# Graph attention, batch 0: scores by small products of their own, with the order of the first stretch rewritten

## The chip, the cores and the metric

One NeuronCore of a Trainium2 chip runs the kernel. The metric is the device time of one launch in microseconds; less is better. Four engines work side by side in order of their own programs and meet at semaphores: TensorE (PE; its weight loads are shown apart as PEld), VectorE (DVE), ScalarE (ACT) and GpSimd (POOL). SyncE (SP) issues every DMA.

## What is computed

For 8 batches of 1024 nodes with 128 features (`x`) and an integer adjacency of 1024 x 1024 per batch:

```
h   = max(layernorm(x), 0)
Wh  = h @ W.T
si, sj = Wh @ a1, Wh @ a2
e   = leaky_relu(si[:, None] + sj[None, :], slope 0.2)
att = softmax(where(adj > 0, e, -9e15), over j)
out = x + elu(att @ Wh)
```

All is float32.

## The kernel before, in words

A batch has 8 tiles of 128 nodes. The adjacency arrives already turned (sources j on the partitions, targets i along the row). The exponential of a leaky sum is written with factors, so that the weight of an edge is, up to a shift, the larger of a row `g` (exp of 0.8 si, the same on all partitions) and a column `q` (exp of -0.8 sj), cut off by a marking of the edges, and what belongs to the source alone, exp(sj - m), is multiplied into the source's row of Wh. Softmax's sum comes as a 129th column of ones.

For each batch the steps are:

- VectorE takes row statistics of x (L438, `row_statistics`), GpSimd the reciprocal deviation (L243), VectorE normalises in two halves of four tiles (L454, `normalise`).
- TensorE transposes the normalised rows in two halves (`fill_hT`, L682); ScalarE drains them with a Relu and a row sum (`drain_hT`, L300) to `hT`, and spreads the sum (`widen_hsum`, L305).
- TensorE multiplies each tile of hT with `u` of 130 columns: two score columns, then the 128 of W (`fill_wh`, L693), in three banks of 3, 3 and 2 tiles; ScalarE drains them to `wh` (`drain_wh`, L315).
- VectorE takes the maximum of sj per partition (L464, and L465 the largest score for a check at the end), TensorE transposes it (`fill_m`, L702; L700 in front of it is the product for the column sums), VectorE takes the maximum over nodes, the shift `minus_m` (`score_shift`, L470). ScalarE makes `b_col` with it (`exp_shifted`, L332), GpSimd multiplies it into `v` (`scale_rows`, L248).
- ScalarE makes `g_col` and `q_col` (`exp_factors`, L326 and L327), TensorE turns g into a row (`fill_g`, L709).
- ScalarE marks edges from the adjacency, two source tiles at a time (`mark_edges`, L338; for batch 0's first tiles L363 and L367). VectorE makes the weights of a source tile from row, column and marks (`edge_weights`, L481; L489 for the two halves of the first).
- TensorE adds the source tile to all 8 target tiles (`sum_source`, and `product`, L717), eight products of 129 columns per source. The last two sources follow in `finish_tiles`.
- VectorE copies the sums out (L499), takes the reciprocal (L505), GpSimd divides (L254), ScalarE and VectorE apply elu, GpSimd adds x (L260), SyncE stores.

A float32 product is two records of a weight load and a matmul in the profile, a transpose one. There are eight PSUM banks: three of sums (`acc`), two for the row of g, three for preparation (`prep`). The preparation of batch n + 1 is woven into the sources of batch n by hand: TensorE's order stands in L771 to L801, ScalarE's in L354 to L390, VectorE's in L511 to L580, GpSimd's in L272 to L284. There is no planner; each engine runs in its written order and waits at semaphores, among them:

- `sum_source` waits for the weights of its source tile, and at the first of a batch for v and for the copied sums of the batch before;
- `fill_g(n)` waits for the factors and until all weights of the batch before are made;
- `fill_wh(n, i)` waits for the drained halves of hT.

SyncE issues x, then adjacency chunks of 1 MB (two source tiles). The slots hold two batches, so a chunk of batch n + 2 is issued when the chunk of batch n in its slot has been marked (L194). Filler matmuls on zeros (`warm`, L757) stand in the first stretch: 12 before the weights arrive, 3 and 2 around the first transposes, and 4 behind `fill_g(0)`.

The order of VectorE in the first stretch, as an example of the hand-written ones:

```
score_maxima(0)
score_shift(0)
first_edge_weights()
edge_weights(0, 1)
dve.wait_ge(rstd_ready, 3)
xn_free(1)
normalise(1, 0)
edge_weights(0, 2)
normalise(1, 1)
```

Of the kernel before, what the change touches and what calls it, by code (L numbers as in the profile page):

```python
# [9 lines left out]
ALU = mybir.AluOpType  # L10
ACT = mybir.ActivationFunctionType
AX = mybir.AxisListType


def graph_attention_kernel(nc, x, adj, adj_turned, params, out):
    BATCHES, P, TILES, D = x.shape
    N = TILES * P
# [27 lines left out]
    with ctx:  # L45
# [3 lines left out]
        def sem(name):  # L49
            return ctx.enter_context(nc.semaphore(name))  # L50
# [54 lines left out]
        factors_ready, b_ready = sem("factors_ready"), sem("b_ready")  # L105
        g_filled, v_ready = sem("g_filled"), sem("v_ready")
        g_head_filled, head_weighted = sem("g_head_filled"), sem("head_weighted")
        head_marked, adj_head_loaded = sem("head_marked"), sem("adj_head_loaded")
        edges_ready, weighted, weights_read = sem("edges_ready"), sem("weighted"), sem("weights_read")
        num_summed, num_copied, rden_ready = sem("num_summed"), sem("num_copied"), sem("rden_ready")  # L110
# [71 lines left out]
        def bank_of(i, n):  # L182
            if n == LAST and i == TILES - 1:
                return prep[1][:, 0:NW]
            return acc[i // 3][:, (i % 3) * NW:(i % 3 + 1) * NW]

        @block.sync
        def _(sp):
# [50 lines left out]
        @block.gpsimd  # L239
        def _(pool):  # L240
            def reciprocal_deviation(t0, t1, count):
                pool.wait_ge(var_ready, count)
                nc.gpsimd.tensor_tensor(rstd[:, t0:t1], var[:, t0:t1], neg_half[:, t0:t1], ALU.pow  # L243
                                        ).then_inc(rstd_ready, 1)

            def scale_rows(n, t0=0, t1=TILES):
                pool.wait_ge(b_ready, n + 1)
                nc.gpsimd.tensor_tensor(v[:, n % 2, t0:t1], wh[:, n % 2, t0:t1, 2:2 + NW],  # L248
                                        b_col[:, t0:t1].unsqueeze(2).to_broadcast([P, t1 - t0, NW]),
                                        ALU.mult).then_inc(v_ready, 1)  # L250

            def divide(n):
                pool.wait_ge(rden_ready, n + 1)
                nc.gpsimd.tensor_tensor(tiles(y[:, :]), num[:, :, 0:D], spread(rden[:, :], TILES),  # L254
                                        ALU.mult).then_inc(y_ready, 1)

            def residual(n):
                pool.wait_ge(elu_ready, n + 1)
                wait(pool, stored, 16 * n)
                nc.gpsimd.tensor_tensor(res[:, :], ey[:, :], xs[:, n], ALU.add).then_inc(res_ready, 1)  # L260

            nc.gpsimd.memset(ident[:, :], 0.0).then_inc(zeroed, 1)
            nc.gpsimd.memset(ones[:, :], 1.0)
            nc.gpsimd.memset(neg_half[:, :], -0.5).then_inc(consts_ready, 1)
            nc.gpsimd.memset(wh[:, :, :, UW:UW + 1], 1.0).then_inc(consts_ready, 1)
            nc.gpsimd.memset(tiny_row[:, :, D:D + 1], TINY * N).then_inc(consts_ready, 1)
            pool.wait_ge(zeroed, 1)
            nc.gpsimd.affine_select(out=ident[:, :], in_=ident[:, :], compare_op=ALU.not_equal, fill=1.0,
                                    base=0, pattern=[[-1, P]], channel_multiplier=1).then_inc(ident_ready, 1)
            pool.wait_ge(consts_ready, CONSTANTS)  # L270
            reciprocal_deviation(0, HT, 1)
            reciprocal_deviation(HT, TILES, 2)  # L272
            reciprocal_deviation(0, TILES, 3)
            scale_rows(0, 0, 2)
            scale_rows(0, 2, TILES)
            for n in range(BATCHES):
                if n > 0:
                    divide(n - 1)
                if n + 2 < BATCHES:
                    reciprocal_deviation(0, TILES, n + 4)  # L280
                if n + 1 < BATCHES:
                    scale_rows(n + 1)
                if n > 0:
                    residual(n - 1)  # L284
            t0, t1 = LAST_GROUPS[1]
            cols = slice(t0 * D, t1 * D)
            pool.wait_ge(last_pos, 2)
            nc.gpsimd.tensor_tensor(y[:, cols], y[:, cols], x_of(LAST, t0, t1), ALU.add).then_inc(last_z_pool, 1)

            def general_batch(n):  # L290
                pool.wait_ge(gen_var, n + 1)
                nc.gpsimd.tensor_tensor(rstd[:, :], var[:, :], neg_half[:, :], ALU.pow).then_inc(gen_rstd, 1)

            general_path(pool, general_batch, None)

        @block.scalar
        def _(act):
# [56 lines left out]
            drain_hT(0, 0)  # L354
            drain_hT(0, 1)
            widen_hsum(0)
            for i in range(len(WH_FILLS)):
                drain_wh(0, i)
            exp_factors(0)
            act.wait_ge(adj_head_loaded, 16)  # L360
            for half in range(2):
                cols = slice(half * HN, (half + 1) * HN)
                nc.scalar.activation(edges[:, 0, cols], adj_cols[:, 0, 0, cols], ACT.Relu, scale=LARGE  # L363
                                     ).then_inc(head_marked, 1)
            exp_shifted(0)
            act.wait_ge(adj_loaded[0], 16)
            nc.scalar.activation(edges[:, 1], adj_cols[:, 0, 1], ACT.Relu, scale=LARGE).then_inc(edges_ready, 1)  # L367
            mark_edges(0, 1)
            drain_sum(0)
            mark_edges(0, 2)  # L370
            mark_edges(0, 3)
# [62 lines left out]
        def _(dve):  # L434
# [27 lines left out]
            def score_maxima(n):  # L462
                dve.wait_ge(wh_ready, n + 1)
                nc.vector.tensor_reduce(sjmax[:, :], wh[:, n % 2, :, 1], AX.X, ALU.max).then_inc(sjmax_ready, 1)  # L464
                nc.vector.tensor_reduce(smax[:, n:n + 1], wh[:, n % 2, :, 0:2], AX.XY, ALU.max, apply_absolute_value=True  # L465
                                        ).then_inc(smax_found, 1)

# [54 lines left out]
            dve.wait_ge(rstd_ready, 2)  # L522
            normalise(0, 1)
            row_statistics(1)
            score_maxima(0)
            score_shift(0)
            first_edge_weights()
            edge_weights(0, 1)
            dve.wait_ge(rstd_ready, 3)
            xn_free(1)  # L530
            normalise(1, 0)
            edge_weights(0, 2)
            normalise(1, 1)
            edge_weights(0, 3)
            edge_weights(0, 4)
            row_statistics(2)
            edge_weights(0, 5)
            score_maxima(1)
            edge_weights(0, 6)
            score_shift(1)  # L540
            edge_weights(0, 7)
            dve.wait_ge(rstd_ready, 4)
            xn_free(2)
            normalise(2, 0)
            for n in range(1, BATCHES):
                edge_weights(n, 0)
                edge_weights(n, 1)
                if n == 1:
                    normalise(2, 1)
# [127 lines left out]
        def _(pe):  # L677
# [8 lines left out]
            def fill_wh(n, i):  # L686
# [7 lines left out]
                                            start=True, stop=True)  # L694
                last.then_inc(prep_filled, 1)

            def fill_m(n):
                pe.wait_ge(drained, DRAINS * n + 3)
                pe.wait_ge(hsum_ready, n + 1)
                nc.tensor.matmul(prep[2][:, P:P + UW], hsum_wide[:, :], u[:, :], start=True, stop=True)  # L700
                pe.wait_ge(sjmax_ready, n + 1)
                nc.tensor.transpose(prep[2][:, 0:P], sjmax[:, 0:1].to_broadcast([P, P]),  # L702
                                    ident[:, :]).then_inc(m_filled, 1)
# [16 lines left out]
            def sum_source(n, jt):  # L720
                if n == 0 and jt == 0:
                    pe.wait_ge(head_weighted, 1)
                else:
                    pe.wait_ge(weighted, TILES * n + jt + 1)
                if n == 0 and jt in (0, 2):
                    pe.wait_ge(v_ready, 1 + jt // 2)
                elif jt == 0:
                    pe.wait_ge(v_ready, n + 2)
                for i in range(TILES):
                    if n == 0 and jt == 0 and i == HT:  # L730
# [36 lines left out]
            warm(2)  # L767
            fill_hT(0, 1)
            pe.wait_ge(u_ready, 1)
            for i in range(len(WH_FILLS)):  # L770
                fill_wh(0, i)  # L771
            fill_m(0)
            fill_g(0)
            warm(4)
            for n in range(LAST):
                if n > 0:
                    fill_hT(n + 1, 0)
                    fill_hT(n + 1, 1)
                sum_source(n, 0)
                sum_source(n, 1)  # L780
                if n == 0:
                    sum_source(n, 2)
                    fill_hT(n + 1, 0)
                    fill_hT(n + 1, 1)
                    sum_source(n, 3)
                for i in range(len(WH_FILLS)):
                    fill_wh(n + 1, i)
                if n > 0:
                    sum_source(n, 2)
                    sum_source(n, 3)  # L790
                    fill_m(n + 1)
                sum_source(n, 4)
                if n == 0:
                    fill_m(n + 1)
                sum_source(n, 5)
                fill_g(n + 1)
                finish_tiles(n)
# [65 lines left out]
```

## Time and profile before

| | |
|---|---|
| median of 3 runs | 165.36 us (165.1 to 165.55) |
| the profiled execution | 165.9 us, its span 164.0 us |
| TensorE matmuls busy | 154.4 us, 94% of the span |
| VectorE, ScalarE, GpSimd busy | 138.2 (84%), 108.2 (66%), 60.7 (37%) us |
| share of TensorE in the chain that ended last | 91% |
| moved by DMA | 42.32 MB, mean 258 GB/s |

The profile is of one execution. Busy time is the time in which an engine had an instruction of its own in work; register, branch and semaphore instructions are not in it. A bracket behind a row gives the idle time of the engine just ahead of it and what ended that. Weight loads overlap with matmuls and with each other, so the distance from start to start is what a record costs, not its length. The chain that ended last is followed back from the last instruction to what released each step.

### The profile page before, as it was taken

To read this page: it belongs to the slowest core of one execution; us is meant where nothing else is said; L and a number is where in the kernel's file an instruction comes from. 1 tells how busy PE (TensorE), PEld (TensorE's weight loads), DVE (VectorE), ACT (ScalarE), POOL (GpSimd) and SP (SyncE) were. 2 spreads that over 40 slices of the span, in tenths; PEclk is the share of its full clock that TensorE was granted. 3 is DMA by queue.
4 is the path that set the end of the run, shared out by engine and by line. 5 is a ranking of instruction groups with operands and counts; after the bars stand their busy time and mean duration, and the time that the engine had idled before them with its cause. 6 is when DMAs were issued, how large, how long until landed. Compare 5 with 4: busy or idle time off the path is not lost.

```text
span 164.0 us, 3386 instructions
## 1 busy us (share of the span) xinstructions
PE 154.4 (94%) x1349; PEld 152.9 (93%) x1349; DVE 138.2 (84%) x253; ACT 108.2 (66%) x158; POOL 60.7 (37%) x43
## 2 busy tenths in 40 slices
PE   7989999999999999999999999999999999999900
PEld 7979999999999999999999999999999999999900
DVE  1849978999989988999889988999889448997880
ACT  3189869869958499449948598549949866050350
POOL 2435030453462606371453516280454026312220
PEclk9999999999999999999999999999999999999985
DMA  5999999999999994499709992599311000300321
GB/s 164 316 412 425 425 422 416 418 418 420 428 412 367 421 420 184 143 401 420 318 6 342 416 418 110 178 402 424 152 56 76 0 0 2 132 0 0 134 93 41
DMA packets 7794, 42.32 MB, mean 258 GB/s; under 512 B 864, under 2 KB 1504, under 8 KB 3808
## 3 DMA queue, kind: packets, MB, share of 16 engines
q1 hardware_dynamic: 7776, 42.08, 64.5%
q8 instruction: 12, 0.20, 0.5%
q14 instruction: 6, 0.05, 0.1%
HBM read 37.88 MB, written 4.19 MB: 257 GB/s over the span
## 4 chain that ended last, share of the span: by engine, by line
PE 91%; DVE 4%; ACT 2%; issue 1%; DVEq 0%
PE acc L717 67%; PE prep L693 8%; PE prep L682 4%; PE acc L757 4%; PE g_row L709 4%; DVE xn L609 1%; PE prep L700 1%; DVE num L589 1%; DVE hT L595 1%; PE prep L702 1%; DVE y L602 1%; ACT y L397 1%; PE prep L717 1%; ACT wh L315 1%; DVE rden L593 0%
## 5 line engine op out<-in xcount | busy, mean ns | idle before, releaser
L717 PE MATMUL acc<-v,weights 128*128 128x129 f32 x1008 | 118.6, 275 | 0.0
L717 PEld LDWEIGHTS acc<-v,weights 128*128 128x128 f32 x1008 | 115.4, 192 | 0.5 <-issue 0.2
L481 DVE SCALAR_TENSOR_TENSOR weights<-g_row,q_col,edges 128x1024 f32<-128x1024 f32 x63 | 78.1, 1273 | 4.1 <-PE g_row L709 4.0
L338 ACT ACTIVATE edges<-adj_cols 128x2048 bf16<-128x2048 int32 x31 | 59.0, 1907 | 24.4 <-DVE weights L481 22.4
L248 POOL TENSOR_TENSOR v<-wh,b_col 128x1032 f32<-128x1032 f32 (+2 forms) x9 | 15.4, 1720 | 40.4 <-ACT b_col L332 40.4
L254 POOL TENSOR_TENSOR y<-num,rden 128x1024 f32<-128x1024 f32 x7 | 13.3, 1896 | 23.6 <-DVE rden L505 23.6
L260 POOL TENSOR_TENSOR res<-ey,xs 128x1024 f32<-128x1024 f32 x7 | 16.5, 2356 | 14.0 <-DVE ey L509 14.0
L243 POOL TENSOR_TENSOR rstd<-var,neg_half 128x8 f32<-128x8 f32 (+1 forms) x9 | 13.5, 1503 | 14.6 <-DVE var L443 14.2
L454 DVE SCALAR_TENSOR_TENSOR xn<-xs,stats,rstd 128x128 f32<-128x128 f32 x64 | 18.0, 340 | 0.3 <-POOL rstd L243 0.3
L693 PE MATMUL prep<-w_all,hT 128*128 128x130 f32 x128 | 15.9, 276 | 0.1
L693 PEld LDWEIGHTS prep<-w_all,hT 128*128 128x128 f32 x128 | 15.0, 191 | 0.4 <-ACT hT L300 0.3
L438 DVE BATCH_NORM_STATS2 stats<-xs 128x6 f32<-128x256 f32 x32 | 11.3, 415 | 2.5 <-DMA xs<-in_x 2.5
L300 ACT ACTIVATE hT<-prep 128x512 f32<-128x512 f32 x16 | 9.3, 586 | 6.1 <-PE prep L682 6.1
L343 ACT ACTIVATE ey<-y 128x1024 f32<-128x1024 f32 x7 | 7.3, 1043 | 6.0 <-POOL y L254 6.0
L315 ACT ACTIVATE wh<-prep 128x390 f32<-128x390 f32 (+1 forms) x24 | 9.7, 454 | 1.9 <-PE prep L693 1.7
L499 DVE TENSOR_TENSOR num<-acc,tiny_row 128x387 f32<-128x387 f32 (+1 forms) x21 | 10.0, 509 | 0.1
L682 PE MATMUL prep<-ident,xn 128*128 128x128 f32 x64 | 8.6, 274 | 0.0
L757 PE MATMUL acc<-idle 128*128 128x128 f32 x42 | 7.6, 348 | 1.1 <-DVE idle L511 1.1
L509 DVE SCALAR_TENSOR_TENSOR ey<-ey,y 128x1024 f32<-128x1024 f32 x7 | 8.5, 1213 | 0.0
L709 PE MATMUL g_row<-ident,g_col 128*128 128x128 f32 x64 | 8.4, 274 | 0.0
L470 DVE TENSOR_REDUCE minus_m<-prep 128x1 f32<-128x128 f32 x8 | 2.3, 291 | 6.8 <-PE prep L702 6.8
L757 PEld LDWEIGHTS acc<-idle 128*128 128x128 f32 x42 | 7.1, 259 | 1.1 <-DVE idle L511 1.1
(52 smaller groups left out, 78.8 us busy)
## 6 DMA issues: line engine op xcount, KB each, us to landing
adj_cols<-in_adj_turned SPq DMA_DIRECT2D x31, 1024.0 KB, 13.0
xs<-in_x SPq DMA_DIRECT2D x7, 512.0 KB, 5.8
out<-res SPq DMA_DIRECT2D x7, 512.0 KB, 3.0
adj_cols<-in_adj_turned SPq DMA_DIRECT2D x2, 512.0 KB, 6.6
xs<-in_x SPq DMA_DIRECT2D x2, 256.0 KB, 2.9
out<-xn SPq DMA_DIRECT2D x2, 192.0 KB, 3.1
w_all<-in_params SPq DMA_DIRECT2D x1, 129.0 KB, 3.7
out<-xn SPq DMA_DIRECT2D x2, 64.0 KB, 3.8
```

The source lines that it names most:

```text
L243: nc.gpsimd.tensor_tensor(rstd[:, t0:t1], var[:, t0:t1], neg_half[:, t0:t1], ALU.pow).then_inc(rstd_ready, 1)
L248: nc.gpsimd.tensor_tensor(v[:, n % 2, t0:t1], wh[:, n % 2, t0:t1, 2:2 + NW], b_col[:, t0:t1].unsqueeze(2).to_broadcast([P, t1 - t0, NW]), ...
L254: nc.gpsimd.tensor_tensor(tiles(y[:, :]), num[:, :, 0:D], spread(rden[:, :], TILES), ALU.mult).then_inc(y_ready, 1)
L260: nc.gpsimd.tensor_tensor(res[:, :], ey[:, :], xs[:, n], ALU.add).then_inc(res_ready, 1)
L338: nc.scalar.activation(edges[:, 2 * c:2 * c + 2], adj_cols[:, slot], ACT.Relu, scale=LARGE).then_inc(edges_ready, 1)
L454: done = nc.vector.scalar_tensor_tensor(xn[:, t * D:(t + 1) * D], x_of(n, t, t + 1), stats[:, n % 2, t, 1:2], rstd[:, t:t + 1].to_broadcas ...
L481: nc.vector.scalar_tensor_tensor(weights[:, jt], g_row[:, :], q_col[:, n % 2, jt:jt + 1], edges[:, jt], ALU.max, ALU.min).then_inc(weighte ...
L682: last = nc.tensor.transpose(prep[half][:, t * P:(t + 1) * P], xn[:, (half * HT + t) * D:(half * HT + t + 1) * D], ident[:, :])
L693: last = nc.tensor.matmul(bank[:, (t - t0) * UW:(t - t0 + 1) * UW], hT[:, t * P:(t + 1) * P], u[:, :], start=True, stop=True)
L709: last = nc.tensor.transpose(g_row[:, t * P:(t + 1) * P], g_col[:, t:t + 1].to_broadcast([P, P]), ident[:, :])
L717: return nc.tensor.matmul(bank_of(i, n), weights[:, jt, i * P:(i + 1) * P], v[:, n % 2, jt], start=jt == 0 and (i % 3 == 0 or alone), stop ...
L757: last = nc.tensor.matmul(acc[1][:, 0:P], idle[:, :], idle[:, :], start=True, stop=True)
```

## The change

In batch 0, sixteen score columns are made by eight products of hT with the first two columns of u, into the third bank of sums (`first_scores`), four for each half of hT; the first bank of the projection stands between them. The factors, the score maximum and b_col read this bank in PSUM instead of the drained wh, and ScalarE's exponentials wait for VectorE's maximum, since both read that bank. The two other banks of the projection are multiplied behind the row of g, and drained behind the marking of tiles 2 and 3. The four filler products are gone. GpSimd makes v in parts of 3 and 5 tiles instead of 2 and 6. VectorE makes four weightings ahead of batch 1's normalisation; batch 0's check of the largest score moves behind the fifth. TensorE runs sources 0 to 3, then batch 1's transposes, source 4, batch 1's projection, source 5, the row of g and then the shift. VectorE's shift of batch 1 comes behind the first weighting of batch 1. Batches 2 to 7 keep their order.

```
+        first_scores = acc[2][:, 0:2 * TILES].rearrange("p (t c) -> p t c", c=2)
...
-            scale_rows(0, 0, 2)
-            scale_rows(0, 2, TILES)
+            pool.wait_ge(drained, 3)
+            scale_rows(0, 0, 3)
+            pool.wait_ge(wh_ready, 1)
+            scale_rows(0, 3, TILES)
...
             widen_hsum(0)
-            for i in range(len(WH_FILLS)):
-                drain_wh(0, i)
-            exp_factors(0)
+            drain_wh(0, 0)
+            act.wait_ge(scores_filled, 1)
+            act.wait_ge(sjmax_ready, 1)
+            nc.scalar.activation(g_col[:, :], first_scores[:, :, 0], ACT.Exp, scale=FACTOR)
+            nc.scalar.activation(q_col[:, 0], first_scores[:, :, 1], ACT.Exp, scale=-FACTOR).then_inc(factors_ready, 1)
             act.wait_ge(adj_head_loaded, 16)
-            for half in range(2):
-                cols = slice(half * HN, (half + 1) * HN)
-                nc.scalar.activation(edges[:, 0, cols], adj_cols[:, 0, 0, cols], ACT.Relu, scale=LARGE
-                                     ).then_inc(head_marked, 1)
-            exp_shifted(0)
+            nc.scalar.activation(edges[:, 0, 0:HN], adj_cols[:, 0, 0, 0:HN], ACT.Relu, scale=LARGE
+                                 ).then_inc(head_marked, 1)
+            act.wait_ge(m_ready, 1)
+            nc.scalar.activation(b_col[:, :], first_scores[:, :, 1], ACT.Exp, bias=minus_m[:, 0:1]).then_inc(b_ready, 1)
+            nc.scalar.activation(edges[:, 0, HN:N], adj_cols[:, 0, 0, HN:N], ACT.Relu, scale=LARGE
+                                 ).then_inc(head_marked, 1)
             act.wait_ge(adj_loaded[0], 16)
             nc.scalar.activation(edges[:, 1], adj_cols[:, 0, 1], ACT.Relu, scale=LARGE).then_inc(edges_ready, 1)
             mark_edges(0, 1)
+            drain_wh(0, 1)
+            drain_wh(0, 2)
             drain_sum(0)
...
-            score_maxima(0)
+            dve.wait_ge(scores_filled, 1)
+            nc.vector.tensor_reduce(sjmax[:, :], first_scores[:, :, 1], AX.X, ALU.max).then_inc(sjmax_ready, 1)
             score_shift(0)
             first_edge_weights()
-            edge_weights(0, 1)
+            for jt in range(1, HT):
+                edge_weights(0, jt)
             dve.wait_ge(rstd_ready, 3)
             xn_free(1)
             normalise(1, 0)
-            edge_weights(0, 2)
             normalise(1, 1)
-            edge_weights(0, 3)
             edge_weights(0, 4)
+            largest_score(0)
             row_statistics(2)
-            edge_weights(0, 5)
+            for jt in range(5, TILES):
+                edge_weights(0, jt)
             score_maxima(1)
-            edge_weights(0, 6)
-            score_shift(1)
-            edge_weights(0, 7)
             dve.wait_ge(rstd_ready, 4)
             xn_free(2)
             normalise(2, 0)
             for n in range(1, BATCHES):
                 edge_weights(n, 0)
+                if n == 1:
+                    score_shift(1)
                 edge_weights(n, 1)
...
+            def fill_scores(half):
+                pe.wait_ge(drained, half + 1)
+                for t in range(half * HT, (half + 1) * HT):
+                    last = nc.tensor.matmul(first_scores[:, t], hT[:, t * P:(t + 1) * P], u[:, 0:2],
+                                            start=True, stop=True)
+                if half:
+                    last.then_inc(scores_filled, 1)
...
-                if n == 0 and jt in (0, 2):
-                    pe.wait_ge(v_ready, 1 + jt // 2)
-                elif jt == 0:
+                if n == 0 and jt in (0, 3):
+                    pe.wait_ge(v_ready, 1 + jt // 3)
+                elif n > 0 and jt == 0:
                     pe.wait_ge(v_ready, n + 2)
...
             pe.wait_ge(u_ready, 1)
-            for i in range(len(WH_FILLS)):
-                fill_wh(0, i)
+            fill_scores(0)
+            fill_wh(0, 0)
+            fill_scores(1)
             fill_m(0)
             fill_g(0)
-            warm(4)
-            for n in range(LAST):
...
+            fill_wh(0, 1)
+            fill_wh(0, 2)
+            for jt in range(HT):
+                sum_source(0, jt)
+            fill_hT(1, 0)
+            fill_hT(1, 1)
+            sum_source(0, 4)
+            for i in range(len(WH_FILLS)):
+                fill_wh(1, i)
+            sum_source(0, 5)
+            fill_g(1)
+            fill_m(1)
+            finish_tiles(0)
+            for n in range(1, LAST):
```

## Rows read from the trace of the kernel before

**Rows 1.** The page, busy us, share of the span and records of each engine

```profile
PE 154.4 (94%) x1349; PEld 152.9 (93%) x1349; DVE 138.2 (84%) x253; ACT 108.2 (66%) x158; POOL 60.7 (37%) x43
```

**Rows 2.** The chain of waits, first sources of batch 1: start us, us, what

```profile
33.15 3.58 PE acc L717 x32
```

**Rows 3.** Timeline of weight loads, 5 to 14 us: start us, us, engine, line

```profile
5.79 0.30 PEld L764 LDWEIGHTS acc<-w_all 128*128 128x128 f32 x2
6.01 0.75 PEld L757 LDWEIGHTS acc<-idle 128*128 128x128 f32 x6
...
8.35 0.75 PEld L693 LDWEIGHTS prep<-w_all,hT 128*128 128x128 f32 x6
9.40 1.19 PEld L693 LDWEIGHTS prep<-w_all,hT 128*128 128x128 f32 x10 [0.30 <-ACT hT L300]
...
11.46 0.13 PEld L702 LDWEIGHTS prep<-ident,sjmax 128*128 128x128 f32 x1 [0.65 <-DVE sjmax L464]
11.61 0.85 PEld L709 LDWEIGHTS g_row<-ident,g_col 128*128 128x128 f32 x8
...
13.60 0.52 PEld L717 LDWEIGHTS acc<-v,weights 128*128 128x128 f32 x4 [0.20 <-issue]
```

**Rows 4.** Timeline of weight loads, 13 to 40 us

```profile
19.14 0.91 PEld L682 LDWEIGHTS prep<-ident,xn 128*128 128x128 f32 x8
...
23.59 1.87 PEld L717 LDWEIGHTS acc<-v,weights 128*128 128x128 f32 x16
...
32.01 0.91 PEld L682 LDWEIGHTS prep<-ident,xn 128*128 128x128 f32 x8
32.88 3.65 PEld L717 LDWEIGHTS acc<-v,weights 128*128 128x128 f32 x32
36.68 1.86 PEld L693 LDWEIGHTS prep<-w_all,hT 128*128 128x128 f32 x16
```

**Rows 5.** Timeline of ScalarE, 11 to 40 us

```profile
11.24 0.22 ACT L326 ACTIVATE g_col<-wh 128x8 f32<-128x8 f32 x1
...
11.46 1.13 ACT L363 ACTIVATE edges<-adj_cols 128x512 bf16<-128x512 int32 x2
12.50 0.29 ACT L332 ACTIVATE b_col<-wh,minus_m 128x8 f32<-128x8 f32 x1
...
13.65 1.90 ACT L338 ACTIVATE edges<-adj_cols 128x2048 bf16<-128x2048 int32 x1
...
24.54 3.69 ACT L338 ACTIVATE edges<-adj_cols 128x2048 bf16<-128x2048 int32 x2
...
28.50 3.76 ACT L338 ACTIVATE edges<-adj_cols 128x2048 bf16<-128x2048 int32 x2
34.08 1.91 ACT L338 ACTIVATE edges<-adj_cols 128x2048 bf16<-128x2048 int32 x1 [1.82 <-DMA adj_cols<-in_adj_turned]
35.90 0.58 ACT L300 ACTIVATE hT<-prep 128x512 f32<-128x512 f32 x1
```

**Rows 6.** SyncE's issue at 13.77 in its timeline, and that transfer's landing

```profile
13.77 0.33 SPq L195 DMA_DIRECT2D adj_cols<-in_adj_turned  x1
...
DMA to landing us min/median/max: 20.3/20.3/20.3
```

**Rows 7.** A stretch's window: engines' busy time, clock, DMA share, GB/s

```profile
13.63:32.00 18.37, 18.36 (x162) 18.22 (x163) 16.96 (x34) 16.56 (x21) 4.85 (x3) 1.00 1.02 421
```

**Rows 8.** Timeline of VectorE, 11 to 50 us

```profile
11.82 0.29 DVE L470 TENSOR_REDUCE minus_m<-prep 128x1 f32<-128x128 f32 x1 [0.34 <-PE prep L702]
12.30 1.41 DVE L489 SCALAR_TENSOR_TENSOR weights<-g_row,q_col,edges 128x512 f32<-128x512 f32 x2 [0.19 <-PE g_row L709]
...
14.98 1.13 DVE L454 SCALAR_TENSOR_TENSOR xn<-xs,stats,rstd 128x128 f32<-128x128 f32 x4
16.02 1.28 DVE L481 SCALAR_TENSOR_TENSOR weights<-g_row,q_col,edges 128x1024 f32<-128x1024 f32 x1
```

**Rows 9.** GpSimd on v, 12 to 14 us: duration ns, least, median, most

```profile
L248 POOL TENSOR_TENSOR v<-wh,b_col x2: 617/1048/1480, 12.9 to 13.4; 128x258 f32<-128x258 f32 x1, 128x774 f32<-128x774 f32 x1
```

More of the change, by code:

```diff
@@ L107, in graph_attention_kernel @@
         g_head_filled, head_weighted = sem("g_head_filled"), sem("head_weighted")
+        scores_filled = sem("scores_filled")
         head_marked, adj_head_loaded = sem("head_marked"), sem("adj_head_loaded")
@@ L464, in score_maxima, with largest_score @@
                 nc.vector.tensor_reduce(sjmax[:, :], wh[:, n % 2, :, 1], AX.X, ALU.max).then_inc(sjmax_ready, 1)
+                largest_score(n)
+            def largest_score(n):
+                dve.wait_ge(wh_ready, n + 1)
                 nc.vector.tensor_reduce(smax[:, n:n + 1], wh[:, n % 2, :, 0:2], AX.XY, ALU.max, apply_absolute_value=True
@@ L769, in _ @@
             pe.wait_ge(u_ready, 1)
-            for i in range(len(WH_FILLS)):
-                fill_wh(0, i)
+            fill_scores(0)
+            fill_wh(0, 0)
+            fill_scores(1)
             fill_m(0)
             fill_g(0)
-            warm(4)
-            for n in range(LAST):
-                if n > 0:
-                    fill_hT(n + 1, 0)
-                    fill_hT(n + 1, 1)
+            fill_wh(0, 1)
[12 more added lines that the diff above has]
+            for n in range(1, LAST):
+                fill_hT(n + 1, 0)
+                fill_hT(n + 1, 1)
                 sum_source(n, 0)
                 sum_source(n, 1)
[L781 to L785, printed above, removed]
                 for i in range(len(WH_FILLS)):
                     fill_wh(n + 1, i)
[L788 to L791, printed above, removed]
+                sum_source(n, 2)
+                sum_source(n, 3)
+                fill_m(n + 1)
                 sum_source(n, 4)
-                if n == 0:
-                    fill_m(n + 1)
                 sum_source(n, 5)
```

## The prediction

> **What bounds the kernel now.** I read the shares of the engines first: TensorE's matmuls are busy 94% of the span, VectorE 84%, ScalarE 66% [rows 1]. The chain of waits agrees: TensorE's pieces stand one behind the other, the eight products of one source at 1.79 us (16 records; half of the 3.58) [rows 2]. Eight transposes take 32.88 - 32.01 = 0.87 [rows 4]. What counts is when TensorE's unbroken run begins, and where it is broken. The weight loads show both. Before the first source, at 13.60, TensorE stood idle 0.30 us for the second half of hT and 0.65 for the maxima, and from 11.61 + 0.87 = 12.48 to 13.60 it ran only filler and a wait [rows 3]. The run itself has two breaks. Sources 0 to 2 take 13.60 to 19.14 = 5.54 for 3 x 1.79 = 5.37. And batch 2's projection starts at 36.68, where 32.88 + 3.58 = 36.46 was possible, 0.22 late [rows 2, 4].
>
> The second break decides this case. The projection needs hT, which ScalarE drains at 35.90, straight after it marked the first chunk of batch 2's adjacency at 34.08, and that marking had waited 1.82 us for a transfer [rows 5]. The transfer was issued at 13.77 and took 20.3 us to land, at 34.07 [rows 6], while the DMA engines were full at 421 GB/s [rows 7]. It queues behind megabytes issued earlier; its own issue and the order of the queue are the same in both kernels. So 36.68 is a **pin**: an earlier TensorE waits longer there.
>
> **The start, part by part.** Added: eight score products, two records each. The nearest row is L764, a product with two columns: its two weight loads start 6.01 - 5.79 = 0.22 us before the next one, as far apart as those of 130-column products (10 records from 9.40 in 1.11) [rows 3]. I take 0.11 a record, 16 x 0.11 = 1.76. Bounds: nothing, if narrow loads vanish behind their neighbours, and 0.30 a product (that row's whole length), 2.40; L764 is the same form, so I stay with its spacing.
>
> The Trainium skill (TensorE: Matmul & The Clock Gate, LDWEIGHTS) prices a load by the stationary's columns alone, P/1.2 ns, an estimate of 107 ns here; the row agrees. The same page's section on the back-to-back gap gives narrow matmuls some 25 ns, which would make the sixteen 0.4 us; the row speaks against taking that alone.
>
> In weight-load starts: scores of half 0 from 8.35 to 9.23, three projections (6 x 0.111) to 9.90, scores of half 1 to 10.78. The last score record starts at 10.67. A reader of PSUM starts 0.36 after such a record (L702 at 11.46, its maximum at 11.82) [rows 3, 8], so the score maximum starts at 11.03. Another 0.22 from it to who waits for it (11.24, start of both the maximum and of g, to 11.46) gives g_col at 11.25, against 11.24 now [rows 3, 5]; the drain of wh's first bank is over by then. From g to the transposes is 0.37, so they start at 11.62, against 11.61. **The factors come no earlier**: what the drains of all banks cost before, the sixteen weight loads cost now.
>
> Behind the transposes (0.87, to 12.49) stand the ten projection records moved here (1.11): to 13.60. The filler matmuls are gone and this takes their place. The other needs of source 0 are met: the first half weighting starts 0.69 after the transposes (12.30), as before, and lasts 0.75. The maximum over nodes starts at 11.61, is out at 11.90; ScalarE, after one half marking of 0.57, starts b_col at 12.04 rather than 12.50, GpSimd 0.37 later, at 12.41 instead of 12.87; for three tiles, between the 617 ns of two and the 1480 of six, I take 833 by a straight line: 13.24, plus 0.11 to the load [rows 3, 5, 8, 9]. So v is 0.25 early and unused. TensorE's idle gaps ahead of source 0 stay at half a microsecond or less with real loads where the filler stood, so I leave its clock at the granted 1.00, 2.4 GHz [rows 7]. Start of source 0: 13.60, a change of **0.00**; by the bounds of the narrow products 1.76 earlier to 0.64 later.
>
> **The stretch after.** Sources 1 and 2 no longer wait: the weighting of source 2 stood behind a normalisation (14.98, then 16.02); now it stands only behind its marking (13.65 + 1.90), starts at 15.6 and ends at 16.9, wanted at 17.2 [rows 5, 8]. That wins the 0.17. The second part of v now waits for two drains behind the marking of tiles 2 and 3: about 16.3 plus 1.3 on GpSimd, 17.6, wanted at 18.97 by source 3. After four weightings (1.20 from one to the next) VectorE normalises batch 1 (two times 1.04) to 20.1, and TensorE asks at 20.8; source 4's weighting is out at 21.4, asked for at 21.6: a margin of 0.2, the smallest.
>
> TensorE's sum from 13.60 holds the same operations as before: eight sources 14.32, two sets of eight transposes (hT, g) 1.74, projection 1.79, the shift 0.33, so batch 0 ends at 31.78 instead of 32.01, and with batch 2's transposes (0.87) and two sources batch 2's projection is asked for at 36.2. The row of g is loaded from 27.0 to 27.9, so the first weighting of batch 1 runs from 28.15, and the moved score shift comes behind it (29.35 to 29.7); b_col follows at 29.75 and v at 32.1, asked for at 32.65. Copying of sums starts behind the same operations, at 31.8; the first bank is out by 32.4. No one is late by this.
>
> ScalarE pays. Batch 1's projection moves from before source 4 to behind it, so it ends its loads at 25.2 instead of 23.59, and the two markings of batch 1 stand behind its exponentials: 24.54 becomes 25.2 + 0.95 = 26.15. From there ScalarE needs 28.50 + 3.76 - 24.54 = 7.72 [rows 4, 5] and is free at 33.87 for the marking that lands at 34.07. A margin of 0.20. SyncE's loads released by those markings go out up to 1.6 us later, but wait some 20 us in the queue anyway, so they cost nothing while it is full [rows 6, 7].
>
> So ScalarE marks at 34.08 as before, TensorE loads the projection at 36.68 as before, having waited 0.48 instead of 0.22, and all behind is unchanged. **Sum: 0.0 at the start, 0.26 gained in the stretch behind it (36.46 to 36.2), 0.26 given back at the pin; 0.0 us.** The profiled execution took 165.9 for a span of 164.0 (1.9 around it), 0.5 above the median of the runs; a change of nothing leaves span 164.0 and, against the median 165.36, gives **165.4 us**. A measurement of this kernel tells about 0.3%, 0.5 us, from no change.
>
> **Rivals.**
> *The narrow products are nearly free.* For it: they write only two columns. Against it: L764's spacing. Source 0 would start up to 1.76 us earlier, at 11.84; the span would still be 164.0, since the pin does not move: 165.4. Chance 0.10.
> *The pin gives way*, because the first chunk of batch 2 lands earlier, or TensorE does not come to it as I read. Then the 0.48 us stay: 164.9, and with the first rival down to 163.1. Against it: issue and place of the transfer are unchanged and the engines full [rows 6, 7]. Chance 0.07.
> *Slower: ScalarE's queue passes the landing.* Batch 1's markings now follow its exponentials. If source 0 starts late, ScalarE is free late, one for one, and from 0.20 us on the marking of batch 2's first chunk, hT and the projection are late, since ScalarE is in order. Narrow products at 0.30 each and one more read-out of 0.36 on the way to the factors are 1.0 late: 0.8 lost, 166.2. It counts as slower from 0.7 us of delay at the start. For it: the margin is 0.20, and every step of the start is serial. Against it: the nearest row. Chance 0.13.
> *The change does not do what it says* is half my forecast: the shortcut is there, but its weight loads eat it.
>
> **How the numbers follow.** Forecast 0.70, free narrow products 0.10: both same, 0.80. Faster 0.07, slower 0.13. The range takes the uncovered 0.48 downward, 164.9, and the late ScalarE (0.64 - 0.20 = 0.44, and most of the rival) upward, 166.0; less than 1 in 10 stays outside by the cases, the rest is for what I did not see.
>
> **What would show it.** Right: score loads 0.11 apart; g_col near 11.2; first load of source 0 near 13.6 with no filler before it; no break up to source 3; ScalarE's first marking of batch 2 at about 34.1, released by the DMA; batch 2's projection near 36.7, idle before it near 0.5. Wrong: source 0 off 13.6 by over 0.3; that marking starting late, with no wait for a DMA; or a projection of batch 2 that loads before 36.5.

## The result and the profile after

After the change the kernel takes 164.13 us (median of 9 runs, 163.9 to 164.35), before 165.33 (9 runs, 164.72 to 165.55): a ratio of 0.9937, 95% interval 0.9922 to 0.9951. The forecast was 165.4, no change, from 164.9 to 166.0. It is outside the range, on the faster side. The profiled executions have spans of 164.0 us before and 162.4 after. Two of the twelve runs of experiment two below, 168.44 and 169.85 us, fell into a slower state of the chip and are left out of its time.

The shorter span does not come from where the kernel was changed. The weight loads of the first stretch after the change (start us, us; compare [rows 3]):

```profile
7.94 0.47 PEld L697 LDWEIGHTS prep<-ident,xn 128*128 128x128 f32 x4
8.61 0.97 PEld L715 LDWEIGHTS acc<-w_all,hT 128*128 128x128 f32 x8 [0.20 <-issue]
9.49 0.75 PEld L708 LDWEIGHTS prep<-w_all,hT 128*128 128x128 f32 x6
10.16 0.97 PEld L715 LDWEIGHTS acc<-w_all,hT 128*128 128x128 f32 x8
11.05 0.30 PEld L723 LDWEIGHTS prep<-w_all,hsum_wide 128*128 128x128 f32 x2
11.48 0.13 PEld L725 LDWEIGHTS prep<-ident,sjmax 128*128 128x128 f32 x1
11.82 0.85 PEld L732 LDWEIGHTS g_row<-ident,g_col 128*128 128x128 f32 x8 [0.21 <-ACT q_col L366]
12.64 1.20 PEld L708 LDWEIGHTS prep<-w_all,hT 128*128 128x128 f32 x10
13.76 0.41 PEld L740 LDWEIGHTS acc<-v,weights 128*128 128x128 f32 x3
```

Eight score records take 9.49 - 8.61 = 0.88 us, 0.11 each, as forecast. The first product of hT came 0.26 later in this execution (8.61 against 8.35). The inputs were not to blame: x was normalised from 5.60 on against 5.66, and the weights had landed before TensorE turned to them. The same 24 filler records in front took longer, before and then after:

```profile
1.07 4.80 PEld L757 LDWEIGHTS acc<-idle 128*128 128x128 f32 x24 [1.07 <-DVE idle L511]
```

```profile
1.07 5.17 PEld L780 LDWEIGHTS acc<-idle 128*128 128x128 f32 x24 [1.07 <-DVE idle L525]
```

So the stretch is compared from the first product of hT on: 8.61 to 13.76 is 5.15 us, before it was 8.35 to 13.60, 5.25. The start gained 0.10 by that; experiments nine and ten show that this holds only where the first product is not late.

Then the stretch up to batch 2 (weight loads; compare [rows 4]):

```profile
20.90 0.91 PEld L697 LDWEIGHTS prep<-ident,xn 128*128 128x128 f32 x8
...
31.92 0.47 PEld L697 LDWEIGHTS prep<-ident,xn 128*128 128x128 f32 x4
33.19 0.42 PEld L697 LDWEIGHTS prep<-ident,xn 128*128 128x128 f32 x4 [0.80 <-DVE xn L464]
33.72 3.65 PEld L740 LDWEIGHTS acc<-v,weights 128*128 128x128 f32 x32
37.28 1.87 PEld L708 LDWEIGHTS prep<-w_all,hT 128*128 128x128 f32 x16
```

Batch 0's sources end at 31.92, 18.16 after their start; before, 18.41 (13.60 to 32.01). That is the 0.23 that the terms of the sum give (32.01 to 31.78; its 0.26 comes of rounding 36.23 to 36.2), and 0.02. But between the two halves of batch 2's transposes TensorE now stands idle for VectorE's normalised rows. VectorE and GpSimd at that moment, in their timelines, and the four pieces of that normalisation (duration ns, least, median, most):

```profile
29.73 1.27 DVE L495 SCALAR_TENSOR_TENSOR weights<-g_row,q_col,edges 128x1024 f32<-128x1024 f32 x1
30.93 2.21 DVE L464 SCALAR_TENSOR_TENSOR xn<-xs,stats,rstd 128x128 f32<-128x128 f32 x4
33.05 1.35 DVE L513 TENSOR_TENSOR num<-acc,tiny_row 128x387 f32<-128x387 f32 x3
```

```profile
30.28 1.91 POOL L251 TENSOR_TENSOR v<-wh,b_col 128x1032 f32<-128x1032 f32 x1 [5.43 <-ACT b_col L337]
```

```profile
L464 DVE SCALAR_TENSOR_TENSOR xn<-xs,stats,rstd x4: 342/343/1418, 30.9 to 32.8; 128x128 f32<-128x128 f32 x4
```

One piece of the four took 1418 ns, from 30.93 until 32.35, just past the end of GpSimd's v at 30.28 + 1.91 = 32.19. So the projection of batch 2 is loaded at 37.28, later than the 36.68 of before, and from there on the two traces run nearly alike: VectorE's last row starts at 159.86 against 159.24, 0.62 later. The end should have come later too. It comes 1.5 us earlier (163.97 against 162.43 unrounded), and the difference lies wholly behind the last work of any engine.

The last three stores of before, and then of after (SyncE's issues: duration ns, first and last start us; then the time to landing, least, median, most):

```profile
L222 SPq DMA_DIRECT2D out<-xn x3: 332/332/333, 158.4 to 159.6; - x3
...
DMA to landing us min/median/max: 3.6/4.0/4.4
```

```profile
L225 SPq DMA_DIRECT2D out<-xn x3: 332/332/333, 159.0 to 160.2; - x3
...
DMA to landing us min/median/max: 1.6/1.6/1.9
```

The same three transfers land 2 us sooner after their issue. What else the DMA engines carried suggests a reason, which the experiments then test. The profile lists transfers of instructions, and those on queue q8 are of 16 KB each (12 of them, 0.20 MB); experiment three shows that they follow TensorE's program. Here is that queue in 159 to 162 us of before, and in 157 to 159 of after:

```profile
q8 instruction: 1, 0.02, 2.7%
```

```profile
q8 instruction: 1, 0.02, 2.9%
```

Before has a transfer of 16 KB of instructions beside the last stores, from 160.0 us; after has none in 159 to 162, its last came at 158.0, ahead of them.

### The profile page after: what moved, and what is told of

Its sections match the earlier page's. It is cut to its first block, busy times and chain, and to the rows that moved or that the text cites. A ratio compares the mean times of both kernels' runs of the same rounds, so it can differ in the third digit from the quotient of the medians.

```text
span 162.4 us, 3405 instructions
## 1 busy us (share of the span) xinstructions
PE 155.1 (95%) x1357; PEld 153.9 (95%) x1357; DVE 139.6 (86%) x253; ACT 107.7 (66%) x158; POOL 60.8 (37%) x43
## 4 chain that ended last, share of the span: by engine, by line
PE 90%; DVE 7%; ACT 1%; issue 0%; DVEq 0%
PE acc L740 65%; PE prep L708 9%; PE g_row L732 4%; PE prep L697 4%; PE acc L780 4%; DVE weights L495 2%; DVE xn L464 1%; PE acc L715 1%; DVE xn L624 1%; PE prep L723 1%; DVE num L604 1%; DVE hT L610 1%; DVE y L617 1%; ACT y L407 1%; PE prep L725 1%; PE prep L740 1%
## 5 line engine op out<-in xcount | busy, mean ns | idle before, releaser
L464 DVE SCALAR_TENSOR_TENSOR xn<-xs,stats,rstd 128x128 f32<-128x128 f32 x64 | 19.1, 361 | 0.1
L697 PEld LDWEIGHTS prep<-ident,xn 128*128 128x128 f32 x64 | 7.3, 141 | 0.8 <-DVE xn L464 0.8
L407 ACT ACTIVATE y<-num,rden 128x128 f32<-128x128 f32 x8 | 2.7, 391 | 7.8 <-DVE rden L608 7.8
L780 PE MATMUL acc<-idle 128*128 128x128 f32 x34 | 6.9, 381 | 1.1 <-DVE idle L525 1.1
```

The lines of the kernel that those rows point to most:

```text
L464: done = nc.vector.scalar_tensor_tensor(xn[:, t * D:(t + 1) * D], x_of(n, t, t + 1), stats[:, n % 2, t, 1:2], rstd[:, t:t + 1].to_broadcas ...
L697: last = nc.tensor.transpose(prep[half][:, t * P:(t + 1) * P], xn[:, (half * HT + t) * D:(half * HT + t + 1) * D], ident[:, :])
L780: last = nc.tensor.matmul(acc[1][:, 0:P], idle[:, :], idle[:, :], start=True, stop=True)
```

## The experiments

Each time of before is that of the same group of kernels on the same chip. Experiments one, four and five only add waits that are already met to TensorE's program; two such waits make one instruction (the profile of before lists 3386 instructions, that of experiment one with 32 such waits 3402).

**One: is it the length of TensorE's program?** The change makes TensorE's program 16 instructions longer: eight score products came, four fillers went, and each is two weight loads and two matmuls. The traces have 1357 of each after, 1349 before. In the kernel before:

```
             pe.wait_ge(ident_ready, 1)
+            for _ in range(32):
+                pe.wait_ge(ident_ready, 1)
             pe.wait_ge(w_loaded, 16)
```

> The kernel before, with 16 more instructions (satisfied waits) at the head of TensorE's program; no work added. The profile of after shows its last DVE row 0.6 us later than before, and yet a span 1.6 us shorter, since before's last stores landed at 163.1 with one engine's share 2 us behind the others, beside a 16 KB instruction transfer that started at 160.0. Theory A (the gain of the change is the place of that instruction transfer, set by how many instructions TensorE has before the end): body unchanged, last stores land without the straggler, span about 161.9 and time 1.0 to 2.0 us under before (about 163.7). Theory B (the gain comes of the reordered work): no change, 165.3.

Measured: 163.83 us against 165.07 (ratio 0.9926, 0.9907 to 0.9944). Sixteen idle instructions, with no other edit, give a gain as large as the whole change (0.9937, 0.9922 to 0.9951). The last stores in its trace, and the instruction transfer in 157 to 159 us:

```profile
L222 SPq DMA_DIRECT2D out<-xn x3: 332/332/333, 158.3 to 159.5; - x3
...
DMA to landing us min/median/max: 1.6/1.6/1.9
```

```profile
q8 instruction: 1, 0.02, 4.3%
```

**Two: the way back.** In the kernel after, `warm(12)` becomes `warm(8)`: four fillers of four instructions less, which brings the program back to the length of before.

> The kernel after, with four of its twelve first filler products taken out, which brings TensorE's program back to the length of before (16 instructions fewer). Theory A: the last stores get their straggler again, about 2 us between the last engine's row and the end more than after has; time 165.5 to 166.3, if the start does not move. Theory B: same as after, 164.1, or a little less if the start gets shorter.

Measured: 165.25 (median of ten runs, 164.79 to 166.85; ratio 1.0034, 1.0006 to 1.0062), the gain gone, though a little under the 165.5 to 166.3 that was expected. The start did not move by more than its spread (13.53). The profiled run is one of the fastest, 164.97; a 16 KB transfer is again beside its stores, from 160.5 us, and they land late, by less than before's (row of 159 to 162 us, then the stores):

```profile
q8 instruction: 1, 0.02, 1.9%
```

```profile
L225 SPq DMA_DIRECT2D out<-xn x3: 332/332/332, 158.7 to 159.9; - x3
...
DMA to landing us min/median/max: 2.2/2.8/3.2
```

**Three: no jump.** The kernel before without `general_path(pe, general_batch, general_tile)`, TensorE's share of the fallback for large scores, left out; these inputs do not need it.

> The kernel before without TensorE's part of the fallback for large scores (the branch over it and 477 instructions that no run here executes). Theory A: no instruction transfer of 16 KB beside the last stores, last landing within 0.3 us of its neighbours, span about 162, time about 163.7. Theory B: 165.3.

Measured: 164.03 (0.9942, 0.9919 to 0.9964). The last 16 KB transfer of this kernel lies in 141 to 143 us, there is none behind, and the stores land after 1.6 to 1.9 us. Over the whole execution, the kernel before and then this one have:

```profile
q8 instruction: 12, 0.20, 0.5%
```

```profile
q8 instruction: 10, 0.16, 0.4%
```

The two transfers that are gone are the two last ones, so they brought the code around and behind the branch over the fallback. Theory A stands; theory B, that the reordered work brought the time, falls.

**Four and five: 8 and 64 idle instructions** in the kernel before.

> The kernel before with 8 more idle instructions at the head of TensorE's program (16 more gave 163.83 and moved its last three 16 KB transfers from 142.1, 156.3 and 160.0 to 139.4, 153.5 and 157.4). Theory A says that only the place of the last transfers beside the last stores matters: if they move with 8 as well the time is 163.8, if they stay it is 165.1; a time between, with transfers in the old place, would speak against it.

Measured with 8: 164.22 (0.996, 0.993 to 0.9991), from 163.73 to 165.48 in ten runs, between the two lengths and wider than either. Five of the ten lie within 163.73 to 163.91, the others at 164.53 and above. The profiled one, 163.85, has the last transfer in the new place, 157.6. That the others had it beside the stores is likely but not shown, as they have no trace. The place also does not go in proportion: from 160.0, eight instructions move the last transfer to 157.6 and sixteen to 157.4. Why, no run shows.

> The same with 64 more idle instructions. Theory A: the last transfers come earlier still, by up to 3.6 us (64 instructions at 0.056 us), none is beside the last stores, 163.8, the same as with 16. Rival (each idle instruction at the head costs or gives time at the start): the first source moves from 13.6 to 13.7 and the time follows that instead.

Measured with 64: 170.29 (1.0306, 1.0254 to 1.0358). Both expectations miss: the waits stand ahead of the product of the weights, and TensorE came to it 3.7 us late, with a mean granted clock of 0.74 in 8 to 12 us, between the levels 0.50 (1.2 GHz) and 1.00 (2.4 GHz), after it had stood idle for 3.26 us:

```profile
1.07 5.19 PEld L757 LDWEIGHTS acc<-idle 128*128 128x128 f32 x24 [1.07 <-DVE idle L511]
9.52 0.30 PEld L766 LDWEIGHTS acc<-w_all 128*128 128x128 f32 x2 [3.26 <-issue]
```

The first source comes at 18.62. This says nothing on length alone, but one thing on the end: everything is 5 us late there, a 16 KB transfer lies in 163 to 167 us, and the last stores again take up to 3.5 us to land:

```profile
q8 instruction: 1, 0.02, 2.2%
```

```profile
DMA to landing us min/median/max: 1.9/3.2/3.5
```

All twelve traces of this document agree: in three (before, experiments two and five) a 16 KB transfer starts after the first of the last three stores is issued, and their median landing is 2.8 to 4.0 us; in nine none does, and it is 1.6 to 1.7. It is the meeting of the two that costs, and not one length or another. How a transfer of 0.9 to 1.4 us can hold the stores for up to 2, no run shows.

**Six: the slow piece.** In the kernel after, VectorE's order around batch 1's first weighting:

```
             normalise(2, 0)
+            normalise(2, 1)
+            score_shift(1)
             for n in range(1, BATCHES):
                 edge_weights(n, 0)
-                if n == 1:
-                    score_shift(1)
                 edge_weights(n, 1)
-                if n == 1:
-                    normalise(2, 1)
```

> The kernel after, with VectorE's second half of batch 2's normalisation and the shift of batch 1 moved ahead of batch 1's first weighting. After shows TensorE idle 0.80 us for that half, whose first piece took 1418 ns instead of 343, ending with GpSimd's v (30.28 to 32.20). Theory P (VectorE and GpSimd exclude each other for this kind of instruction): piece back at 0.34, no idle gap before the transposes, time 0.6 to 0.9 us under after, about 163.4. Rival (the piece was slow for another reason, as batch 2's data or the moved order): a piece over 1 us stays and nothing is gained.

Measured: 163.24 (0.9892, 0.9871 to 0.9912), 0.9 us under after. The eight pieces take 343 to 348 ns each, GpSimd's v starts behind them, and the transposes run through:

```profile
26.44 2.18 DVE L464 SCALAR_TENSOR_TENSOR xn<-xs,stats,rstd 128x128 f32<-128x128 f32 x8
```

```profile
29.95 1.91 POOL L251 TENSOR_TENSOR v<-wh,b_col 128x1032 f32<-128x1032 f32 x1 [5.43 <-ACT b_col L337]
```

```profile
31.59 0.91 PEld L695 LDWEIGHTS prep<-ident,xn 128*128 128x128 f32 x8
32.46 3.65 PEld L738 LDWEIGHTS acc<-v,weights 128*128 128x128 f32 x32
36.41 1.86 PEld L706 LDWEIGHTS prep<-w_all,hT 128*128 128x128 f32 x16 [0.30 <-issue]
```

**Seven: the same order, but GpSimd held.** In the kernel after, GpSimd waits for the second half (`pool.wait_ge(xn_ready, 6)`) before v of batch 1.

> The kernel after, with GpSimd's v of batch 1 held until VectorE's second half of batch 2 is normalised. VectorE's order is as in after. Theory P (the two exclude each other): the piece that took 1418 ns takes 0.34, the gap before the transposes goes, and TensorE waits instead for v, some 1.2 us, before batch 1's first source; time 0.3 to 0.9 over after. Rival (the piece is slow by its own order or data): it stays above 1 us.

Measured: 164.44, in a single run, so its time says little; the trace decides. The piece is back at its usual length (four in 1.13 us), in the same place of VectorE's order as in after, with GpSimd behind it and TensorE waiting for v (rows of VectorE, GpSimd and TensorE):

```profile
30.75 1.13 DVE L466 SCALAR_TENSOR_TENSOR xn<-xs,stats,rstd 128x128 f32<-128x128 f32 x4
```

```profile
31.96 1.91 POOL L251 TENSOR_TENSOR v<-wh,b_col 128x1032 f32<-128x1032 f32 x1 [7.28 <-DVE xn L466]
```

```profile
33.94 3.65 PEld L742 LDWEIGHTS acc<-v,weights 128*128 128x128 f32 x32 [1.29 <-issue]
```

So it was GpSimd's instruction that held the piece, and not the piece's data or order. The Trainium skill (SBUF — State Buffer, on its two separate sides) says that a VectorE operation with two inputs in SBUF and a GpSimd operation reading SBUF shut each other out for the whole instruction; by that rule, the trace agrees, 1418 ns against 343. The weightings, which read one of their inputs in PSUM, took 1237 to 1284 ns over all 63 in after, beside GpSimd or not.

**Eight: the pin.** The kernel of experiment six, and in batch 1's round ScalarE drains batch 2's hT before it marks the chunk:

```
+                if n == 1:
+                    prepare(n + 1)
                 if n < LAST:
                     mark_edges(n + 1, 0)
-                    if n > 0:
+                    if n > 1:
                         prepare(n + 1)
```

> The last kernel (early half) with one more exchange: in batch 1's round ScalarE drains batch 2's hT before it marks the first chunk of batch 2's adjacency, so that TensorE's projection of batch 2 no longer stands behind that chunk's landing. In the early-half kernel TensorE was ready at 32.46 + 3.57 = 36.03 and loaded at 36.41. Theory of the pin: load at 36.0 with no idle time before it, time 0.3 to 0.4 us under 163.24, about 162.9. Rival (the markings moved behind make VectorE late, so that the gain comes back as a wait for weights of batch 2): same time, an idle gap before a source of batch 2.

Measured: 163.34 (0.9911, 0.9878 to 0.9944), not to be told from 163.24. The mechanism shows in its trace: two sources start at 32.85 and the projection at 36.42, exactly 3.57 later, where experiment six had 3.95 (32.46 to 36.41). But the first source of this execution came 0.39 later (13.81 against 13.42), with 5.20 us for the 24 filler records against 4.22: that differs from one execution to the next and is not of the edit. The 0.38 is seen in the trace and not in the times; whether it is worth anything stays open.

**Nine and ten: the two parts alone**, both with TensorE's program at the length of after. First the change's start with before's order from the first weightings on:

> The change's start alone: score products, factors from PSUM, two banks of the projection behind the row of g, fillers gone; all orders from the first weightings on as in before. TensorE's program has the length of after. By the prediction's sum the start gives 0.0, so: first source at 13.6 to 13.8, time as of before with 16 more instructions, 163.8, within 0.3. If the start is worth something by itself, less than 163.5; if its serial reads cost, 164.1 or more.

Measured: 163.40 (0.9913, 0.9883 to 0.9942, four runs). The first product of hT to the first source: 8.25 to 13.40, again 5.15. Then before's start with the change's order behind it:

> The other part alone: before's start, then the change's order of weightings, sources, row of g and shift, with 16 idle instructions so that TensorE's program has the length of after. If the reorder carries the loss seen in after (VectorE's second half of batch 2 beside GpSimd's v): the idle gap of 0.8 before the second transposes is there, and the time is 0.3 to 0.6 us above before with 16 more instructions, 164.1 to 164.4. If not: 163.6 to 163.8 (three waits of source 2 saved).

Measured: 164.54 (0.9978, 0.9964 to 0.9993), with the idle gap in its place:

```profile
33.06 0.42 PEld L681 LDWEIGHTS prep<-ident,xn 128*128 128x128 f32 x4 [0.80 <-DVE xn L454]
```

In this trace, with before's start, the first product of hT came at 8.61 as in after, and the first source at 13.64: 5.03 us. So the new start takes 5.15 to 5.16 whenever its first product comes (six traces), before's start 5.25 where that is early (five traces) and 5.03 where it is late (this one). Against its like, after's start lost 0.12.

At the same length of program, then: before 163.83, the start alone 163.40, the reorder alone 164.54, both 164.13, and both with the early half 163.24 (three groups, with before at 165.07, 164.95 and 165.33). By these medians the reorder costs 0.7 net with either start. Taken by the ratios to before of the same group it is 0.9 with before's start (0.9978 against 0.9926, intervals apart) and 0.4 with the new one (0.9937 against 0.9913, intervals overlap). Its cause is the one held piece of VectorE's. Mended, the kernel beats both: after, and by 0.6 us before at the same length.

## Why the prediction missed

- **The step that failed is "all behind is unchanged".** The sum looked at TensorE's work up to batch 2's projection and took the rest of the program as fixed. The rest is fixed in work but not in time: from VectorE's last row to the end of the span there were 163.97 - 159.53 = 4.4 us before and 162.43 - 160.15 = 2.3 after. Experiments one, two and three show that this 2 us follows the length of TensorE's program, which sets whether a transfer of its instructions falls beside the last stores. No rival had it. That the time fell is thus not the work of the shortcut, which the change was made for: it is a side effect of 16 more instructions. The profile of before showed the place ahead of time: its last stores of 64 KB had 3.8 us to landing, and nothing in the forecast asked why.
- **"No one is late by this" failed**, in VectorE's second half of batch 2, given the usual 1.04 us although GpSimd's v now lay beside it. It took 2.2; experiments six and seven show why. Moved as it was, the score shift sent v over it. Before, v ran from 28.51 to 30.42 and that half only from 31.14. The reorder, for which the sum had 0.26 gained and given back, became a loss of 0.4 to 0.9.
- **The pin was read too firmly.** The first chunk's marking started at 34.08 in the trace of before, but at 33.29 in experiment one, which has the same issue and order. The wait exists, as experiments six (0.38) and eight (0.0) show in the weight loads; its moment moves by 0.8 from one execution to the next. In after it never decided, since TensorE was late itself.
- **The start**: the sum had 0.00, the traces have 0.10 gained where the first product is early and 0.12 lost where it is late; the price of the score products was right, 0.11 a record. By time, the start alone is 163.83 - 163.40 = 0.4 faster, but its ratio (0.9913) and that of experiment one (0.9926) have intervals that overlap widely, so no gain by time is shown. The two traces differ by 0.10 in this stretch and by 0.3 to 0.4 at the end of the span, told below.
- **The stretch of batch 0** gained 0.25 by the trace, 0.23 by the sum.
- ScalarE's queue behaved as summed. In after it runs three markings from 30.26 without a break, 5.51 us (the first of batch 2 the third of them), so the third starts at 30.26 + 5.51 - 1.91 = 33.86, where the sum had 33.87. The slower rival, which needed it late, did not come about.

By the profiled executions: from the first product of hT to the last group of weight loads 155.56 - 8.61 = 146.95 us against 154.94 - 8.35 = 146.59, 0.36 longer; 0.26 from the later first product of hT; 2.2 less at the end: together the 1.5 by which the spans differ.

## What to carry to other kernels

Where the last stores' landing ends the span, look at how long they take and what else the DMA engines carry just then; an edit anywhere in a long program can move an instruction transfer into or out of that moment. So before believing a gain of under one per cent, compare the change with a kernel of the same program length, for example by putting idle instructions into the one before. And when a GpSimd instruction is moved in time, list the VectorE instructions with two inputs in SBUF that it will then lie beside: each can be held until it ends.

## What had not been expected of the hardware

- Where a transfer of 16 KB of instructions lay beside the last three stores, their landing took 2 us longer (4.0 against 1.6 in the median). The Trainium skill (Runtime: NRT & Kernel Launch, on the mechanics of instruction fetch) has the instructions refilled in blocks of 16 KiB, at a cost mostly hidden. The size agrees. So does the rest in the middle of the kernel: one such transfer starts at 31.2 us of before, and the two sources around it take their usual 3.58 (28.43 to 32.01). At the end of the kernel it does not, and there the measurement decides.
- Between two program lengths lay one, 8 instructions more, whose runs spread from 163.73 to 165.48.
- Sixty-four instructions of idle waits at the head cost 5.0 us at the first source: 3.7 until the product of the weights, and 1.3 behind it, where TensorE's clock had fallen. Eight and sixteen moved the first source by 0.1 (13.67 and 13.72 against 13.60).
- Kernels with before's start have 0.3 to 0.4 us more between VectorE's last end and the end of the span even where the stores land early (2.6 in experiments one, three, four and ten, 2.3 in after, six, seven, eight and nine). It lies behind the landing of the last store: 1.0 us from there to the end against 0.6. The traces of the two kinds differ by one instruction of ScalarE's and two or three of GpSimd's. This was not tried, and its cause stays open.
